# One block instead of two, the second group of an attention moved up, and a first batch of one tile in linear attention

## What was changed

- All six phases stand in one block without the drain of GpSimd, and the barrier after the clearing of the semaphores is gone. The second attention and the second experts go on with the semaphores of the first, counted from where these stand (`sem.at`). The loads of linear attention wait for the first experts' scatters.
- Load: the constants come in two transfers, the mask of the heads and the identity first. The aggregates of a tile follow its own statistics at once. The shift (`means`) of group 0 is put after the statistics of tile 1, that of group 1 after those of tile 4. The table of ScalarE's functions is loaded before its first wait.
- Attention: groups are tiles 0, 1, 2 to 3 and 4 to 7. At step 1 tile 1's stages stand ahead of the rest (`AT_STEP_1`).
- Linear attention: batches are tile 0, 1 to 3, and then fours; `normalise` of tile 0 follows its scale. For tile 0 the rectify is done at step 8 (was 9), the outer product ahead of the others in its step, the running sums and `absorb` at step 9 (was 10).

```diff
-def straight(stages, count, buffers):
+def straight(stages, count, buffers, sooner=()):
+    first = {stage for stage, _ in sooner}
     for i in range(count + max(lag for _, lag in stages)):
+        for stage, step in sooner:
+            if i == step:
+                stage(0, 0, 0)
         for stage, lag in stages:
-            if 0 <= i - lag < count:
+            if (1 if stage in first else 0) <= i - lag < count:
                 stage(i - lag, (i - lag) % buffers, (i - lag) // buffers)
...
-    with nc.Block() as block:
+    with nc.Block(no_gpsimd_drain=True) as block:
...
-    nc.clear_and_free_semaphores([semaphore for phase in phases for semaphore in phase["sem"].of.values()])
-    nc.all_engine_barrier()
+    nc.clear_and_free_semaphores(list({semaphore.num: semaphore for phase in phases
+                                       for semaphore in phase["sem"].of.values()}.values()))
...
-            act.dma_start(w["const"][:, :], dram["const"]).then_inc(sem["const"], 16)
+            act.dma_start(w["const"][:, 0:FIRST_WIDTH], dram["const"][:, 0:FIRST_WIDTH]).then_inc(sem["first"], 16)
             act.dma_start(w["early"][:, :], dram["early"]).then_inc(sem["early"], 16)
             act.dma_start(w["wide"][:, :], dram["wide"].partition_broadcast(P)).then_inc(sem["wide"], 16)
+            act.dma_start(w["const"][:, FIRST_WIDTH:], dram["const"][:, FIRST_WIDTH:]).then_inc(sem["const"], 16)
...
+                if j in means_after:
+                    means_after[j](dve)
...
+    PORTIONS = [(0, 1), (1, 2), (2, 4), (4, NJ)]
...
+    AT_STEP_1 = {ACT_ORDER[0]: [("normalise", 0), ("turned", 0), ("queries", 0)], DVE_ORDER[0]: [("products", 0)],
+                 PE_ORDER[0]: [("turn", 0), ("queries", 0), ("scores", 1), ("keys", 0)], POOL_ORDER[0]: []}
...
+        second = AT_STEP_1[order[0]] + [entry for entry in order if entry not in AT_STEP_1[order[0]]]
+        return [(name, i - lag) for i in range(steps) for name, lag in (second if i == 1 else order)
...
+            act.preload_act_table_set("natural_log_exp_and_others")
             for semaphore, count in begun["scalar"]:
                 act.wait_ge(semaphore, count)
-            act.preload_act_table_set("natural_log_exp_and_others")
...
-    BATCHES = NT // LOADED
+    BATCH = [0, 1] + list(range(LOADED, NT + 1, LOADED))
+    BATCHES = len(BATCH) - 1
...
         def sync(sp):
+            for semaphore, count in begun:
+                sp.wait_ge(semaphore, count)
...
+                if b == 0:
+                    normalise(0, 0, 0)
...
-            straight([(products, 11), (rotate, 11), (outer, 12)], NT, 8)
+            straight([(products, 11), (rotate, 11), (outer, 12)], NT, 8, [(outer, 12)])
...
-                      (cosines, 7), (value, 7), (finish, 13), (normalise, 5), (turned_q, 9)], NT, 8)
+                      (cosines, 7), (value, 7), (finish, 13), (normalise, 5), (turned_q, 9)], NT, 8, [(normalise, -1), (rectify, 8)])
...
-                      (output, 12), (running(2), 10), (absorb, 10), (turn, 5)], NT, 8)
+                      (output, 12), (up_to[2], 10), (absorb, 10), (turn, 5)], NT, 8, [(up_to[1], 9), (up_to[0], 9), (up_to[2], 9), (absorb, 9)])
...
+            means_after.update({1: att1["means"](0), 4: att1["means"](1)})
...
+        in_one_block(nc, [loaded, att1, exp1, linear, att2, exp2])
```

More of the change, by code:

```diff
@@ L50, in const_columns, with after @@
     return where, at
[L53 to L57, removed]
+def after(engine, sem, name, count):
+    if count > 0:
+        engine.wait_ge(*sem.at(name, count))
 def apart(engine):
@@ L126, in __init__ @@
     def __init__(self, nc, phase, names):
-        self.of = {}
+        self.of, self.before = {}, {}
         for entry in names.split():
@@ L134, in __getitem__, with at, again @@
         return self.of[name]
+    def at(self, name, count):
+        return self.of[name], self.before.get(name, 0) + count
+    def again(self, counts):
+        other = Names(None, "", "")
+        other.of, other.before = self.of, counts
+        return other
 def in_one_block(nc, phases):
-    with nc.Block() as block:
+    with nc.Block(no_gpsimd_drain=True) as block:
         @block.sync
@@ L199, in vector @@
                 dve.memset(w["values"][b][:, :], 1.0)
[L200 to L209, removed]
+            for j in range(NJ):
+                dve.wait_ge(*sem.at(f"x_loaded{j % 4}", 16 * (j // 4 + 1)))
+                for s in range(S):
+                    g = s * NJ + j
+                    dve.bn_stats(stats[:, g * 6:(g + 1) * 6], x_all[:, s, j, :]).then_inc(sem["stats"], 1)
+                dve.wait_ge(*sem.at("stats", S * (j + 1)))
+                for s in range(S):
+                    g = s * NJ + j
                     dve.bn_aggr(w["moments"][:, g * 2:(g + 1) * 2], stats[:, g * 6:(g + 1) * 6])\
                        .then_inc(sem["moments"], 1)
-            dve.wait_ge(sem["const"], 16)
-            dve.wait_ge(sem["wide"], 16)
+                if j in means_after:
+                    means_after[j](dve)
+            dve.wait_ge(*sem.at("const", 16))
+            dve.wait_ge(*sem.at("wide", 16))
             dve.tensor_copy(w["before16"][:, :], c["before"])
@@ L264, in bank @@
             return banks.enter_context(nc.psum_tensor(f"{tag}_{name}", [P, 512], F32))
-        sem = Names(nc, tag, "logs scales means n nb xb late tails nT nT_sb q k v q_sb products scoresT scoresT_sb "
+        sem = earlier or Names(nc, "att", "logs scales means n nb xb late tails nT nT_sb q k v q_sb products scoresT scoresT_sb "
                     "scores top shifted exps sums inv att weighted totals oT_sb proj r stats1 moments1 log1 rstd1 nmr1 "
@@ L338, in second @@
             def second(j, u, r):
-                pool.wait_ge(sem["n"], S * (j + 1))
+                for semaphore, count in begun["halved"] if j == 0 else []:
+                    pool.wait_ge(semaphore, count)
+                pool.wait_ge(*sem.at("n", S * (j + 1)))
                 pool.tensor_tensor(x_all[:, :, j, :], x_all[:, :, j, :], bcast_mid(w["be2h"][:, :], S), ALU.add)\
@@ L362, in vector @@
             dve.memset(zeros[:, :], 0.0).then_inc(sem["empty"], 1)
[L363 to L369, removed]
+            for k in range(2):
+                if not means_there:
+                    means(k)(dve)
             def products(j, u, r):
-                dve.wait_ge(sem["q_sb"], j + 1)
-                dve.wait_ge(sem["k"], j + 1)
-                after(dve, sem["scoresT"], j - 1)
+                dve.wait_ge(*sem.at("q_sb", j + 1))
+                dve.wait_ge(*sem.at("k", j + 1))
+                after(dve, sem, "scoresT", j - 1)
                 for s in range(S):
@@ L405, in invert @@
             def invert(j, u, r):
-                dve.wait_ge(sem["sums"], j + 1)
-                after(dve, sem["att"], j)
+                dve.wait_ge(*sem.at("sums", j + 1))
+                after(dve, sem, "att", j)
                 dve.reciprocal(inv[:, :], sums[:, :]).then_inc(sem["inv"], 1)
             def attention(j, u, r):
-                dve.wait_ge(sem["inv"], j + 1)
-                after(dve, sem["weighted"], S * j)
+                dve.wait_ge(*sem.at("inv", j + 1))
+                after(dve, sem, "weighted", S * j)
                 dve.tensor_tensor(att[:, :].rearrange("p (s t h) -> p s t h", s=S, t=S),
@@ L436, in statistics @@
             def statistics(j, u, r):
-                dve.wait_ge(sem["r"], j + 1)
-                after(dve, sem["moments1"], S * j)
+                dve.wait_ge(*sem.at("r", j + 1))
+                after(dve, sem, "moments1", S * j)
                 for s in range(S):
@@ L442, in aggregate @@
             def aggregate(j, u, r):
-                dve.wait_ge(sem["stats1"], S * (j + 1))
-                after(dve, sem["nmr1"], j)
+                dve.wait_ge(*sem.at("stats1", S * (j + 1)))
+                after(dve, sem, "nmr1", j)
                 for s in range(S):
@@ L465, in rank @@
             def rank(j, u, r):
-                dve.wait_ge(sem["tied"], j + 1)
-                after(dve, sem["first"], j)
+                dve.wait_ge(*sem.at("tied", j + 1))
+                after(dve, sem, "first", j)
                 dve.tensor_tensor(ranked[:, :].rearrange(se, s=S), tied[:, :].rearrange(se, s=S), bcast_mid(c["rank"], S),
@@ L471, in highest_rank @@
             def highest_rank(j, u, r):
-                dve.wait_ge(sem["ranked"], j + 1)
-                after(dve, sem["chosen"], j)
+                dve.wait_ge(*sem.at("ranked", j + 1))
+                after(dve, sem, "chosen", j)
                 dve.tensor_reduce(first[:, :], ranked[:, :].rearrange(se, s=S), AX.X, ALU.max).then_inc(sem["first"], 1)
             def choose(j, u, r):
[L478 to L481, removed]
+                dve.wait_ge(*sem.at("first", j + 1))
+                after(dve, sem, "rank", j - 1)
+                after(dve, sem, "placed", j - 1)
+                after(dve, sem, "counts", j)
```

(105 more changed lines are left out.)

428 lines of the change are left out of this document (225 added, 203 removed).

## The computation

```python
def ffn(x):                       # S = 4 attends, B = 1024 is the batch
    y = layer_norm(x + mha(x), g1, be1)          # 4 heads of 32
    return layer_norm(y + moe(y), g2, be2)       # argmax over 8 experts, relu MLP

def linear_attention(x):          # 16 heads of 8, along the 1024 positions
    Q, K = relu(rope(x @ wq)), relu(rope(x @ wk)); v = x @ wv
    kv = cumsum(K outer v); k = cumsum(K)
    return ((Q . kv) / (Q . k + 1e-6)) @ wo

x = x + 0.5 * ffn(layernorm(x))
x = x + linear_attention(layernorm(x))
x = x + 0.5 * ffn(layernorm(x))
```

## The kernel as it stood

| | |
|---|---|
| time, median of 3 | 609.9 us |
| the profiled execution's own time | 609.58 us |
| its span | 607.4 us |
| mean granted TensorE clock | 0.911 |
| busy, share of the span: TensorE matmul, VectorE, ScalarE, GpSimd | 78%, 73%, 60%, 50% |

### Profiler output for the unedited kernel

One profiled execution on the slowest core, in us unless ns is written; L12 is line 12 of the kernel. 1 busy time (PEld: TensorE's weight loads), 2 busy tenths in 40 slices (PEclk: granted clock), 3 DMA queues, 4 the chain that ended last, 5 costly groups with the idle time before them and its releaser, 6 DMA issues.

```text
span 607.4 us, 13999 instructions
## 1 busy us (share of the span) xinstructions
PE 476.0 (78%) x3568; PEld 377.9 (62%) x3568; DVE 440.4 (73%) x1464; ACT 363.2 (60%) x1134; POOL 301.4 (50%) x306
## 2 busy tenths in 40 slices
PE   2589987389889934799999999578987639969990
PEld 2267665179889932365655666336866538969990
DVE  5379996528587852399999999639999533859692
ACT  1447665238688822576767775444875525869871
POOL 0322575613344441799898899023175560425442
PEclk9999999679999975699999999759999859999996
DMA  9800111273333114000000000000011245324210
GB/s 274 320 1 2 44 64 65 92 201 95 78 89 90 32 32 138 1 2 2 1 1 1 3 1 2 1 0 1 3 62 48 73 155 151 98 63 106 68 32 22
DMA packets 26876, 38.16 MB, mean 63 GB/s; under 512 B 4160, under 2 KB 22464, under 8 KB 26272
## 3 DMA queue, kind: packets, MB, share of 16 engines
q1 hardware_dynamic: 20800, 22.64, 13.2%
q0 software_dynamic: 5568, 13.64, 6.4%
q10 hardware_dynamic: 432, 0.99, 0.5%
HBM read 23.63 MB, written 16.69 MB: 66 GB/s over the span
## 4 chain that ended last, share of the span: by engine, by line
PE 30%; DVE 12%; issue 9%; ACT 5%; DMA 2%; ACTq 1%; SPq 1%; DVEq 1%; POOL 0%; POOLq 0%
PE e_h L851 4%; PE e_o L862 4%; PE la_bank_qkv L1219 3%; PE la_bank_sumB L1210 2%; PE la_bank_sumA L1210 2%; DVE a_prod L377 2%; DVE la_prod L1011 2%; PE la_bank_sumC L1210 2%; PE la_bank_cross L1246 2%; PE a_bank L650 1%; PE la_bank_out L1257 1%; PE a_bank L655 1%; DVE e_hb L878 1%; PE a_bank L710 1%; ACT la_rc L1145 1%
## 5 line engine op out<-in xcount | busy, mean ns | idle before, releaser
L349 POOL DMA_INDIRECT rows_sorted<-w_rows,a_where x64 | 62.2, 971 | 56.9 <-DVE a_where L503 42.2
L851 PE MATMUL e_h<-e_yT,e_w 128*128 128x128 f32 x624 | 83.2, 276 | 5.4 <-DVE e_hb L878 5.4
L862 PE MATMUL e_o<-w_w,e_hT 128*128 x624 | 82.6, 275 | 0.0
L851 PEld LDWEIGHTS e_h<-e_yT,e_w 128*128 128x128 f32 x624 | 75.8, 192 | 6.3 <-issue 6.2
L862 PEld LDWEIGHTS e_o<-w_w,e_hT 128*128 128x128 f32 x624 | 75.8, 192 | 0.0
L1096 POOL TENSOR_TENSOR la_kv<-la_relu,w_values 128x1152 f32<-128x1152 f32 x32 | 69.5, 2174 | 8.9 <-ACT la_relu L1163 8.9
L878 DVE TENSOR_TENSOR e_hb<-e_h,w_late 128x512 f32<-128x512 f32 x78 | 53.9, 691 | 22.9 <-PE e_h L851 22.7
L792 POOL DMA_INDIRECT out<-e_out,e_rows x39 | 37.4, 959 | 61.7 <-DVE e_out L914 60.8
L792 POOL DMA_INDIRECT rows_x<-e_out,e_rows x39 | 37.4, 959 | 61.4 <-DVE e_out L914 60.5
L335 POOL TENSOR_TENSOR w_rows<-a_n,w_wide 128x512 f32<-128x512 f32 x16 | 20.4, 1274 | 84.2 <-ACT a_n L562 84.0
L808 ACT ACTIVATE e_w<-w_w 128x512 f32 x78 | 48.0, 616 | 12.7 <-issue 11.5
(11 more groups left out here) (155 smaller groups left out, 1226.0 us busy)
## 6 DMA issues: line engine op xcount, KB each, us to landing
e_rows<-rows_sorted SPq DMA_DIRECT2D x78, 130.0 KB, 2.3
w_w<-in_w SPq DMA_DIRECT2D x2, 2048.0 KB, 13.1
rows_sorted<-in_tails SPq DMA_DIRECT2D x16, 130.0 KB, 3.4
w_rows<-in_x SPq DMA_DIRECT2D x8, 256.0 KB, 4.9
w_rows<-rows_x SPq DMA_DIRECT2D x8, 256.0 KB, 4.9
rows_sorted<-w_rows,a_where POOLq DMA_INDIRECT x64
rows_sorted<-in_tails SPq DMA_DIRECT2D x1, 910.0 KB, 6.0
rows_x<-e_out,e_rows POOLq DMA_INDIRECT x39, 2.3
```

What stands on the lines that cost most here:

```text
L349: pool.indirect_dma_start(dram["sorted"], bass.IndirectOffsetOnAxis(ap=where[:, j * S + s:j * S + s + 1], axis=0), rows[:, s, j, :], None) ...
L851: last = pe.matmul(pH[u % 2][:, k * P:(k + 1) * P], w1[u % 2][:, k * P:(k + 1) * P], yT[u % 4][:, :], start=True, stop=True)
L862: last = pe.matmul(pO[u % 2][:, 0:D], hT[u % 2][:, k * P:(k + 1) * P], w["w2"][:, bass.ds(e * DF + k * D, D)], start=False, stop=(k == NC ...
```

## Forecast, written ahead of the run

The prediction took idle TensorE time at the heads of dependent stages as what counts; savings of 6.8 + 6.5 + 1.5 + 1.6 + 1.5 = 17.9 us gave 592.0 us, 80% range 587.0 to 597.0.

## Measured

Change in run time: -4.1%.

| | before | after |
|---|---|---|
| time, median | 610.02 us (609.62 to 612.10, 4 runs) | 585.53 us (583.21 to 587.20, 4 runs) |
| the profiled execution's own time and its span | 609.58 and 607.4 us | 583.21 and 581.4 us |

The ratio is 0.9589, 95% interval 0.955 to 0.9629. The profiled execution after the change is the fastest of its four, so the two traces differ by 26.0 us.

What follows compares the result with a forecast made beforehand.

Steps and rivals of the forecast that it cites:

- The first attention: Start of first attention: shift put after the second tile's statistics, products near 17.1 instead of 23.94, about 6.8 us saved.
- The boundary: Between first experts and linear attention: in one block, loads wait only for scatters' writes, going near 225.0; 6.5 us saved.
- The end: After the last scatter's issue, a 9.05 us gap: without the drain and last barrier, 1.5 us saved.
- The head of linear attention: Loads to first running-sum products: one-tile batch and earlier steps bring these some 4 us forward; 1.5 us kept.
- The order of step 1 in the attentions: Second tile's products in both attentions: calling them earlier moves VectorE's wait ahead of first softmax; 0.8 us each, 1.6 together.
- The way to slower: Later sums and softmax stall each following tile, 32 linear and 16 attention: 0.6 us each, 29 us, 621 us; slower 0.03.

## Afterwards

### Why the forecast of faster was right, and its size was wrong

**The main cause.** The change saves 24.5 us (610.02 to 585.53), and nearly half of it is the drain of GpSimd at the end of each of the two blocks. The kernel before without these two drains, and with everything else as it was, took 597.70 us beside 609.39, 11.7 us less. Each drain stands in the trace of before with 5.86 us, and without it each block's end is 5.9 us shorter. The second part is the shift of the first attention: with it put back behind the load work the changed kernel took 592.39 us, 6.9 us more than 585.53. The other 6 us, got by subtraction, are small pieces, named below.

**The first attention, right in the wait that it named, its number partly by luck.** The prediction took 6.8 us off because the first tile's shift no longer waits for all load work on VectorE. The first products moved from 23.94 to 17.17 us, 6.77 earlier, and with the shift put back they started at 24.66. But the forecast of 17.1 was the start of normalising, taken as 9.7, and the 7.41 us from there to the products. Normalising started at 8.95, and TensorE had the keys ready at 16.29 (14.38 + 1.91). The products then waited for VectorE, whose last load instruction starts at 17.01. So load work still stood in the way for 0.9 us, which the prediction did not have, and an earlier start than forecast made up for it. It also said that this gain stays because VectorE is busy afterwards. In four traces whose kernels are the same up to there, the first experts' last scatter ended at 213.26, 214.27, 215.87 and 216.27 us, on average 7.8 earlier than the 222.72 of before, where 7.6 were forecast for the stretch, 0.8 of them for the order of step 1. The 9.46 of the profiled run are thus partly luck.

**The boundary, right in kind, a little small.** The prediction had the loads wait 2.3 us for the scatters' writes behind the end of the last issue, and so 6.5 us saved; they wait 1.46, and 7.38 are saved. The 2.3 us run from a scatter's issue, so adding them behind the end of the issue counted part of it twice. The Trainium skill (DMA: Bandwidth & Descriptors, section "Two DMAs through the same engine are not ordered") says that the completion semaphore, arrived in full, is what orders a dependent transfer. The trace after the change agrees as far as it goes: SyncE's queue waits for the scatters and for nothing else before the loads, and they go out 1.46 us after the last issue's end. What an earlier load would have read, no run here shows. The merging that this makes possible is worth little, though: in two blocks without the drain the boundary took 2.95 us.

**The end, the step that failed most.** The prediction said that without the drain and the last barrier 1.5 us come off, "an estimate from the same gap at the boundary". The gap fell from 9.05 to 3.02, by 6.03. That term was mis-sized by 4.5 us, the largest part of the 6.6 by which the saving was larger than forecast (24.5 against 17.9). The two gaps are alike and were priced differently: at the boundary 6.5 were taken off, at the end less than a quarter of that. The drain itself was never priced, although the trace of before holds it, 5.853 and 5.866 us. The Trainium skill (VectorE: DVE Perf Modes, section "The DRAIN you can't avoid") tells of drains of some 12 ns on all engines that are boilerplate before and after a kernel. GpSimd's drain at a block's end belongs to the kernel and is none of these, and its price is the one in the trace. The barrier that was left out is worth almost nothing: with drain and barrier both put back into the changed kernel the gap was 6.58 us, with the drain alone 6.32. Put back into the changed kernel, the drain took 3.25 us and not 5.86; why is open.

**The head of linear attention, too small.** The prediction had the first tile's products of running sums come some 4 us sooner, the second tile gain little, and kept 1.5 us for the whole phase. The stretch from the loads to the last numerator, the last tile's addition into `la_bank_cross`, fell from 154.97 to 150.90. The kernel before without its drains, with no change to linear attention, had 153.34, from its loads at 225.49 to this row:

```profile
378.83 0.30 DVE L1032 TENSOR_TENSOR la_bank_cross<-la_bank_cross,la_sums 128x144 f32<-128x144 f32 x1
```

So 1.6 us came without any change there. These are the windows of 5 us from the loads on in the kernel before: length, busy time and count of TensorE's matmuls, its weight loads, VectorE, ScalarE and GpSimd, then granted clock, DMA share and GB/s.

```profile
231.56:236.56 5.00, 1.95 (x9) 1.95 (x10) 1.86 (x11) 0.24 (x1) 0.00 (x0) 0.50 0.69 196
236.56:241.56 5.00, 3.47 (x11) 1.98 (x10) 1.80 (x10) 2.53 (x11) 0.49 (x1) 0.62 0.82 224
241.56:246.56 5.00, 2.81 (x6) 1.17 (x6) 0.75 (x4) 3.11 (x14) 2.98 (x6) 0.72 0.00 0
```

And these in the kernel before without its drains:

```profile
225.49:230.49 5.00, 1.99 (x9) 1.99 (x10) 1.89 (x11) 0.28 (x1) 0.00 (x0) 0.50 0.73 204
230.49:235.49 5.00, 2.96 (x12) 2.03 (x12) 1.76 (x10) 3.24 (x14) 1.08 (x3) 0.78 0.80 216
235.49:240.49 5.00, 1.76 (x6) 0.62 (x5) 0.74 (x4) 3.89 (x18) 3.25 (x5) 0.91 0.00 0
```

The program is the same in both from the loads on, and the second and third windows have a mean granted clock of 0.78 and 0.91 instead of 0.62 and 0.72. The shorter stretch goes with the faster clock; nothing was run that holds the rest still, so that it is the cause is argued and not shown. A further 1.0 us lies between the kernel before without its drains and the changed kernel with the rectify, outer product and running sums of tile 0 at their old steps, which had 152.31. Inside this phase the batches are what differs between the two; that they are the cause is not shown, as the granted clocks differ here too. The last 1.4 us, down to 150.90, go with the earlier steps: three more traces that have them took 150.60 to 150.89, but a fourth, with the shift of the first attention put back, took 152.39. The earlier rectify, outer product and running sums were forecast right as far as they were described: tile 0's products come 3.6 us sooner and the second tile gains little, 1.2. Their worth for the time of the whole is not shown: with the old steps the kernel took 584.38 us (583.53 to 584.57), against 585.53 (583.21 to 587.20).

**The order of step 1 in the attentions, wrong for the second.** The change puts tile 1's stages ahead of the rest at step 1, and the prediction counted 0.8 us for it in each attention. In the second attention the wait of VectorE before tile 1's products grew from 2.09 to 5.32 us although they come sooner, and tile 2's products start 17.23 us after tile 0's, against 16.99 with the old order in an otherwise equal kernel. The saving is used up one tile later. The prediction's own sentence, that the wait only moves, should have led to zero here. In the first attention the 0.8 may be right: with the old order the third tile's products start at 34.24 us, against 32.91 to 33.80 in four traces with the new. The time of the whole, 586.55 us with the old order, does not settle it.

**The way to slower.** The prediction gave a small chance to a slower kernel, in which the sums and softmax that are put later in their engines' queues stall each following tile. This did not show: linear attention became 4.07 us shorter, and from the last numerator to the last scatter nothing lies outside 211.70 to 213.06 us in the traces with or without the reorder.

**The range.** It reached from 587.0 to 597.0 and had room for an error of 5 us in the sum; the end alone took 4.5 of it.

### What to carry to other kernels

Look up what a block's end costs before pricing a merge: the trace lists the queue instructions of that line, and here one DRAIN of 5.86 us at each of two ends was most of the gaps of 8.84 and 9.05 us. Leaving the drain out of the two-block kernel, which already waits for all its scatters there, gave 11.7 of the 24.5 us, and the merge itself 1.5 at the boundary. When a small instruction on a busy engine's list stands between a ready input and an idle pipeline, as the shift behind the load statistics did, look at what else stands on that list: moving the shift forward paid 6.8 us at the first products and 6.9 in the time, and the products then waited 0.9 us for the load work that was left in front of them. Moving one tile's work ahead of its neighbour's in linear attention paid 3.6 us at that tile and 1.2 at the next.

### What the runs showed of the hardware that was not expected

- The drain of GpSimd's queue at the end of a block took 5.853 and 5.866 us in the kernel of two blocks and 3.252 us, twice the same, in the kernel of one block, though in each case the program has GpSimd wait for all its scatters first. Why it differs stays open.
- The other engines' drains at the same place took 0.13 (SyncE) to 0.81 us (TensorE), and clearing the range of semaphores 0.59 to 0.85 us.
- The changed kernel's runs spread over 4.0 us (583.21 to 587.20), the runs of before beside them over 2.5 (609.62 to 612.10). Up to the first experts' last scatter four traces of the same instructions differ by 3.0 us. In the window from 160 to 180 us, which lies in the first experts, the changed kernel's trace, the earliest of the four, has the full granted clock (columns as above):

```profile
160.00:180.00 20.00, 20.00 (x180) 20.00 (x181) 18.47 (x65) 18.93 (x53) 9.83 (x11) 1.00 0.36 99
```

The latest of them, the changed kernel with the drain back, has 0.91 there, and 10 scatters on GpSimd instead of 11:

```profile
160.00:180.00 20.00, 18.52 (x153) 18.56 (x154) 17.52 (x61) 16.57 (x47) 9.45 (x10) 0.91 0.35 92
```
